# Router products inside the norm, two norms in one pass, and a quarter of the shared expert after the gathered ones

## The edit

In `norm_transpose` the second pass is dropped: with `twice`, the square root is taken of var·(1+eps) + eps², which is the product of both norms' roots. The router's products move from the two expert functions into `norm_transpose`, four for each block, the products of a block behind the turning of the next. In `capacity_block` three blocks of the shared expert stand ahead of the experts and the fourth behind them, with VectorE making its hidden tiles; the inversion moves up by one job and is split among its products; three gathers are issued in a row. In `routed_experts` the gates are copied in four pieces instead of two, the first gate product waits for two of them, and the exponentials come one step later.

```diff
 def norm_transpose(...)
-    rounds = 2 if twice else 1
+    scale, offset = (1.0 + EPS, EPS * EPS) if twice else (1.0, EPS)
...
-            for r in range(rounds):
-                ...
-                        nc.vector.tensor_scalar(ve[:, b, :], mv[:, b % 2, :, 1], EPS, None, ALU.add)...
+                    nc.vector.tensor_scalar(ve[:, b, :], mv[:, b % 2, :, 1], scale, offset, ALU.mult, ALU.add)...
...
         def _(act):
-                    nc.scalar.activation(dst, tp[:, b, :], ACT.Identity, bias=shift, scale=gain)
+                    nc.scalar.activation(dst, tp[:, b, :], ACT.Identity, bias=shift, scale=gain).then_inc(entered.sem, 1)
...
         def _(pe):
+            def score(b):
+                pe.wait_ge(entered.sem, entered.at(b + 1))
+                for t in range(b * TPB, (b + 1) * TPB):
+                    ins = nc.tensor.matmul(logits[:, t, 0:Wr.shape[1]], xnT[:, t * P:(t + 1) * P], Wr[:, :], start=True, stop=True)
+                if b == B - 1:
+                    ins.then_inc(S["have"].sem, 1)
+
             for b in range(B):
...
                 ins.then_inc(turned.sem, 1)
+                if logits is not None and b:
+                    score(b - 1)
+            if logits is not None:
+                score(B - 1)
...
 def routed_experts(...)
-            for n in range(NT):
-                ins = nc.tensor.matmul(logits[:, n, 0:EX], xnT[:, n * P:(n + 1) * P], Wr[:, 0:EX], start=True, stop=True)
-            ins.then_inc(have.sem, 1)
...
-            pe.wait_ge(gates_ready.sem, gates_ready.at(1))
             for f in range(FT):
+                pe.wait_ge(gates_ready.sem, gates_ready.at(2 if f == 0 else 4))
...
-                if f == 4:
+                if f == 5:
...
-            for h in range(2):
-                ins = nc.scalar.activation(gateT[:, h * 1024:(h + 1) * 1024], gp[0:96, h, :], ACT.Copy)
-            ins.then_inc(gates_ready.sem, 1)
+            for h in range(4):
+                nc.scalar.activation(gateT[:, h * T:(h + 1) * T], gp[0:96, h // 2, (h % 2) * T:(h % 2 + 1) * T], ACT.Copy).then_inc(gates_ready.sem, 1)
...
 def capacity_block(...)
-    jobs = [("shared", c) for c in range(B)] + [("expert", e) for e in range(E)]
-    SHARED = B * FT
+    FRONT = B - 1
+    jobs = [("shared", c) for c in range(FRONT)] + [("expert", e) for e in range(E)] + [("shared", FRONT)]
+    SHARED = FRONT * FT
...
         def _(pool):
+            for j in range(FRONT):
+                for f in range(FT):
+                    multiply(j, f)
+            pool.wait_ge(known.sem, known.at(1))
+            pool.wait_ge(put_in.sem, put_in.at(16 * B))
+            for e in range(3):
+                fetch(e)
+            pool.wait_ge(targets.sem, targets.at(1))
+            pool.wait_ge(outbox_zeroed, 16 * OUT_PIECES)
             for j, (kind, e) in enumerate(jobs):
...
+                if kind == "expert":
+                    if e and e + 2 < E:
                         fetch(e + 2)
                     put(j, e)
...
         def _(pe):
-            for n in range(NT):
-                ins = nc.tensor.matmul(logits[:, n, 0:E], xnT[:, n * P:(n + 1) * P], Wr[:, :], start=True, stop=True)
-            ins.then_inc(have.sem, 1)
...
-                    if f == 1 and j >= 1 and not (kind == "expert" and i == 0):
+                    if j > FRONT and kind == "shared":
+                        if f == 0:
+                            down_products(j - 1)
+                    elif f == 1 and j >= 1 and not (kind == "expert" and i == 0):
                         down_products(j - 1)
-                    if j == 3 and f == 0:
-                        for piece in range(4):
-                            invert(piece)
+                    if j == FRONT - 1 and f == 1:
+                        invert(0)
+                    if j == FRONT - 1 and f == 2:
+                        invert(1)
+                        invert(2)
+                    if j == FRONT - 1 and f == 3:
+                        invert(3)
...
         def _(act):
-                    if j == 1 and f == 0:
+                    if j == 0 and f == 3:
                         act.wait_ge(expd.sem, expd.at(1))
                         nc.scalar.activation(ex[:, :], ex[:, :], ACT.Exp).then_inc(expd.sem, 1)
...
         def _(dve):
+                w = width[kind]
...
-                    nc.vector.tensor_tensor(hid[:, j % 2, f, 0:CAP], sg[:, u % 2, 0:CAP], pu[:, u % 2, 0:CAP], ALU.mult).then_inc(hidden.sem, 1)
-                    if f == 1 and i >= 1:
+                    nc.vector.tensor_tensor(hid[:, j % 2, f, 0:w], sg[:, u % 2, 0:w], pu[:, u % 2, 0:w], ALU.mult).then_inc(hidden.sem, 1)
+                    if f == 1 and j > FRONT:
                         take(j - 1)
```

More of the change, by code:

```diff
@@ L100, in stand_alone, with norm_transpose @@
     engine.sem_inc(signal.sem, 1)
-def norm_transpose(nc, S, X, xnT, ident, twice=False, gain=None, shift=None, xn=None):
-    rounds = 2 if twice else 1
+def norm_transpose(nc, S, X, xnT, ident, twice=False, gain=None, shift=None, xn=None, logits=None, Wr=None):
+    scale, offset = (1.0 + EPS, EPS * EPS) if twice else (1.0, EPS)
     with ExitStack() as ctx:
@@ L113, in norm_transpose, with normalise @@
         var_ready, std_ready, norm_ready, turned = S["var"], S["std"], S["norm"], S["turned"]
-        rs_ready, pool_norm = S["centred"], S["squared"]
+        rs_ready, pool_norm, entered = S["centred"], S["squared"], S["x_entered"]
         block = ctx.enter_context(nc.Block())
-        def source(r):
-            return X if r == 0 else xn
-        def normalise(engine, r, b, tiles):
+        def normalise(engine, b, tiles):
             for t in tiles:
-                ins = engine.tensor_scalar(xn[:, b * TPB + t, :], source(r)[:, b * TPB + t, :],
+                ins = engine.tensor_scalar(xn[:, b * TPB + t, :], X[:, b * TPB + t, :],
                                            mv[:, b % 2, t, 0:1], rs[:, b, t:t + 1], ALU.subtract, ALU.mult)
@@ new lines, in _ @@
+            for step in range(B + 1):
+                b, done = step, step - 1
+                if b < B:
+                    for t in range(TPB):
+                        ins = nc.vector.bn_stats(stats[:, b % 2, t, :], X[:, b * TPB + t, :])
+                    counted = own.mark(ins)
+                if step:
+                    dve.wait_ge(std_ready.sem, std_ready.at(done + 1))
+                    nc.vector.reciprocal(rs[:, done, :], sd[:, done, :]).then_inc(rs_ready.sem, 1)
+                if b < B:
+                    own.until(counted)
+                    if b >= 2:
+                        dve.wait_ge(pool_norm.sem, pool_norm.at(b - 1))
+                    for t in range(TPB):
+                        ins = nc.vector.bn_aggr(mv[:, b % 2, t, :], stats[:, b % 2, t, :])
+                    counted = own.mark(ins)
+                if step:
+                    dve.wait_ge(rs_ready.sem, rs_ready.at(done + 1))
+                    normalise(nc.vector, done, range(TPB - POOL_TILES)).then_inc(norm_ready.sem, 1)
+                if b < B:
+                    own.until(counted)
+                    nc.vector.tensor_scalar(ve[:, b, :], mv[:, b % 2, :, 1], scale, offset, ALU.mult, ALU.add).then_inc(var_ready.sem, 1)
@@ L162, in _ @@
         def _(pool):
[L163 to L167, removed]
+            for b in range(B):
+                pool.wait_ge(rs_ready.sem, rs_ready.at(b + 1))
+                normalise(nc.gpsimd, b, range(TPB - POOL_TILES, TPB)).then_inc(pool_norm.sem, 1)
         @block.scalar
         def _(act):
[L171 to L174, removed]
+            for b in range(B):
+                act.wait_ge(var_ready.sem, var_ready.at(b + 1))
+                nc.scalar.activation(sd[:, b, :], ve[:, b, :], ACT.Sqrt).then_inc(std_ready.sem, 1)
             for b in range(B):
@@ L178, in _ @@
                 if gain is None:
-                    nc.scalar.activation(dst, tp[:, b, :], ACT.Copy)
+                    nc.scalar.activation(dst, tp[:, b, :], ACT.Copy).then_inc(entered.sem, 1)
                 else:
-                    nc.scalar.activation(dst, tp[:, b, :], ACT.Identity, bias=shift, scale=gain)
+                    nc.scalar.activation(dst, tp[:, b, :], ACT.Identity, bias=shift, scale=gain).then_inc(entered.sem, 1)
         @block.tensor
         def _(pe):
+            def score(b):
[4 more added lines that the diff above has]
+                    ins.then_inc(S["have"].sem, 1)
             for b in range(B):
-                pe.wait_ge(norm_ready.sem, norm_ready.at((rounds - 1) * B + b + 1))
-                pe.wait_ge(pool_norm.sem, pool_norm.at((rounds - 1) * B + b + 1))
+                pe.wait_ge(norm_ready.sem, norm_ready.at(b + 1))
+                pe.wait_ge(pool_norm.sem, pool_norm.at(b + 1))
                 for t in range(TPB):
@@ L190, in _ @@
                 ins.then_inc(turned.sem, 1)
+                if logits is not None and b:
+                    score(b - 1)
+            if logits is not None:
```

(44 more changed lines are left out.)

## The computation

```python
def _L0_ffn_ref(x, ln_g, ln_b, Wr, W1, W3, W2, W1s, W3s, W2s):   # called as x + ffn(_layernorm(x), ...)
    h = _layernorm(x, ln_g, ln_b).reshape(Tn, D)                 # so the norm is taken twice
    logits = h @ Wr
    top_vals, top_idx = jax.lax.top_k(logits, TOP_K)
    gates = jax.nn.softmax(top_vals, axis=-1)
    ...
    keep = pos < CAPACITY
    xe = jnp.zeros((E_ROUTED, CAPACITY, D)).at[idx, pos_c].set(h[tok], mode='drop')
    a = jnp.einsum('ecd,edf->ecf', xe, W1)
    b = jnp.einsum('ecd,edf->ecf', xe, W3)
    ye = jnp.einsum('ecf,efd->ecd', jax.nn.silu(a) * b, W2)
    ...                                                          # routed: gated rows added back per token
    shared = jax.nn.silu(h @ W1s) * (h @ W3s) @ W2s
    return routed + shared

def _L1_ffn_ref(x, gate_w, w_gate, w_up, w_down, sw_gate, sw_up, sw_down, shared_gate_w):
    probs = jax.nn.softmax(x @ gate_w.T); topk_w, topk_i = jax.lax.top_k(probs, 2)
    ...                                                          # combine: normed top-2 weights per token
    out = einsum('te,eth->th', combine, einsum('eti,eih->eth', silu(g) * u, w_down))
    return out + sigmoid(x @ shared_gate_w.T) * so
```

## Baseline

| | us |
|---|---|
| median of three runs | 1771.84 (1765.41 to 1775.71) |
| profiled execution, its own time | 1765.23 |
| its span | 1763.4 |
| TensorE matmul busy | 1411.8 (80%) |
| VectorE busy | 1029.0 (58%) |
| ScalarE busy | 644.1 (37%) |
| GpSimd busy | 419.2 (24%) |

### Its profile

How to read it: one execution, slowest core, us unless ns; L and a number is a source line. 1 busy time by engine, 2 the same in 40 slices (tenths; PEclk the granted TensorE clock), 3 DMA queues, 4 the chain that set the end, 5 groups by cost and what they waited for, 6 DMA issues and landing times. The chain is left out here.

```text
span 1763.4 us, 21997 instructions
## 1 busy us (share of the span) xinstructions
PE 1411.8 (80%) x7738; PEld 790.6 (45%) x7738; DVE 1029.0 (58%) x2102; ACT 644.1 (37%) x1378; POOL 419.2 (24%) x378
## 2 busy tenths in 40 slices
PE   2368778769938984987489999997899958958998
PEld 1113223346623433665256666667444425644443
DVE  3468778573336884622579889881344446632544
ACT  1524334432213432422157677671412212214121
POOL 3112222235521001455044434330300000113000
PEclk9569899968978985899689999999799978968999
DMA  1421020040132215011211111101000020020000
GB/s 47 89 56 28 11 38 2 31 185 13 31 98 85 76 54 210 6 28 38 93 36 26 31 25 31 30 21 45 19 0 1 0 69 1 1 63 1 1 0 24
DMA packets 46089, 72.41 MB, mean 41 GB/s; under 512 B 10857, under 2 KB 27850, under 8 KB 45218
## 3 DMA queue, kind: packets, MB, share of 16 engines
q1 hardware_dynamic: 43298, 65.86, 13.2%
q0 software_dynamic: 2688, 5.21, 1.0%
HBM read 48.47 MB, written 14.29 MB: 36 GB/s over the span
## 5 line engine op out<-in xcount | busy, mean ns | idle before, releaser
L189 PE MATMUL tp<-ident,xn 128*128 128x128 f32 x128 | 35.6, 433 | 161.0 <-DVE xn L122 161.0
L2298 ACT ACTIVATE pt<-st 128x512 f32<-128x512 f32 (+1 forms) x192 | 90.3, 522 | 130.1 <-PE st L2209 79.9
L1858 ACT ACTIVATE prob<-sc,nmax 128x512 f32<-128x512 f32 (+3 forms) x256 | 131.8, 526 | 13.1 <-DVE nmax L1907 13.0
L1919 DVE TENSOR_SCALAR prob<-prob,inv 128x512 f32<-128x512 f32 (+3 forms) x256 | 126.6, 547 | 3.4
L1907 DVE TENSOR_REDUCE nmax<-sc 128x2 f32<-128x1024 f32 (+3 forms) x128 | 102.5, 821 | 34.6 <-PE sc L1809 34.3
L442 DVE TENSOR_TENSOR su<-sg,pu 128x512 f32<-128x512 f32 x78 | 53.6, 687 | 115.5 <-ACT sg L381 115.5
L313 PE MATMUL po<-hid,Wd 128*128 128x512 f32 x208 | 110.6, 614 | 8.9 <-DVE hid L446 7.6
L1868 ACT ACTIVATE probT<-tp 128x1024 f32<-128x1024 f32 (+1 forms) x96 | 84.7, 882 | 86.5 <-PE tp L1819 86.5
L302 PE MATMUL pa<-xnT,Wg 128*128 (+1 forms) x208 | 109.5, 609 | 4.1 <-ACT su L368 4.1
L2362 POOL TENSOR_TENSOR pt<-pt,weight 128x256 f32<-128x256 f32 x64 | 67.1, 1050 | 191.2 <-ACT pt L2298 191.2
L303 PE MATMUL pu<-xnT,Wu 128*128 (+1 forms) x208 | 108.0, 601 | 0.0
(11 more groups left out here) (351 smaller groups left out, 2897.7 us busy)
## 6 DMA issues: line engine op xcount, KB each, us to landing
vb<-v_rows SPq DMA_DIRECT2D x32, 256.0 KB, 5.3
shifted<-plain SPq DMA_DIRECT2D x128, 64.0 KB
Wg<-in_ff_wg SPq DMA_DIRECT2D x2, 2048.0 KB
Wu<-in_ff_wu SPq DMA_DIRECT2D x2, 2048.0 KB
Wd<-in_ff_wd SPq DMA_DIRECT2D x2, 2048.0 KB
outbox<-zeros SPq DMA_DIRECT2D x8, 512.0 KB, 5.2
back<-outbox SPq DMA_DIRECT2D x8, 512.0 KB, 5.8
qs<-parts_q SPq DMA_DIRECT2D x48, 64.0 KB
```

Source lines behind the costliest of these rows:

```text
L1858: ins = nc.scalar.activation(prob[:, s % 3, e, at:at + w], sc[:, s % 2, e, at:at + w], ACT.Exp, bias=nmax[:, s % 3, e, i:i + 1], accum_out ...
L1919: ins = nc.vector.tensor_scalar(p, p, inv[:, s % 3, e, i:i + 1], None, ALU.mult)
L2298: nc.scalar.activation(pt[:, p % 2, e, u * T:u * T + w], st[:, n % 3, 0:w], ACT.Exp).then_inc(expd.sem, 1)
```

## On the chip

Run time went down by 2.7%.

The changed kernel takes 1723.64 us (median of four runs, 1715.54 to 1727.39), beside 1770.38 for the kernel before: a ratio of 0.973, interval 0.968 to 0.978. The forecast had 1737, with 1726 as its low end.

What follows compares the result with a forecast made beforehand. TensorE and the chains feeding it were taken to set the pace; two capacity layers each saving 9.1 us (norm) and 8.4 us (quarter and inversion), 35 us in all, gave 1737 us, range 1726 to 1749.

Steps and rivals of the forecast that it cites:

- The norm's second pass: Norm ahead of each capacity layer: dropping one pass, all on the path, saves 9.1 us a layer; weights don't hold it up.
- The router's products inside the norm: All four layers: first product still waits for ScalarE's copies after all four square roots, so the gain is 0.
- The gates copied in four pieces: Gates by chunk: first gate product 0.8 us earlier, mostly lost on the second, so 0.
- The inversion: Capacity layers, ahead of the first gather: ends 1.7 us sooner, within the 12.2 us cut before the first expert's turn.
- The wait for the first gather: Inversion to first expert's turn: 7.9 us, from 1.4 to start, 3.9 of descriptors and 2.6 landing.
- The quarter behind the experts: End of each capacity layer: 6.9 us of up products delay the read-back by 3.8 us; net -8.4 a layer with the -12.2.
- The experts' own stretch: Seven gathered experts in each capacity layer: given no term of change, 8.1 us each.
- The rival that a wait of some 4 us for the gather would leave all seven experts at half clock: Capacity layers: TensorE's lower clock doubles the experts' 8.1 us each, about 1850 us; chance of slower 0.03.

## Review

### Why the prediction was too high

The time fell from 1770.38 to 1723.64 us, a ratio of 0.973 (0.968 to 0.978). The forecast, 1737 us with a range down to 1726, had the direction and missed the size: the time lies 2.4 us below the range. The two capacity layers gave 42 us and not 35. The medians differ by 46.7 us, the two profiled executions by 40.7; where the other 6 us are, no trace shows. The four runs of each kernel spread over 10 and 12 us.

The main cause is that a capacity layer lost work, slow products and waits in four places of its path, 21 us a layer: a norm's pass of 9.2 us; some 5.9 us by inverting the ranking earlier, in pieces between large products, where TensorE kept its full clock; some 5.9 us by putting the last quarter of the shared expert behind the experts; and 0.8 us by the router. They add up to 21.8, against 21.0 measured together; the experts' stretch, which took some 59.5 us in some layers and some 61 in others, is of the size to make that difference, though no run shows that it does.

- **The norm's second pass, forecast at -9.1 us a layer: right.** With the one-pass norm alone on the kernel before, the way from the first statistics to the first shared product fell from 27.5 to 18.3 us, and the whole took 1741.25 us beside 1767.64. The weights' transfers did not hold the products up.
- **The router's products inside the norm, forecast at 0: right to a microsecond.** ScalarE copies a turned block only after the fourth square root, so the products cannot start sooner than about 1 us after it, and the later blocks' turns then stand between them. With the products put back behind the norm this stretch took 18.3 us instead of 17.4. Moving 7 us of products into a phase in which TensorE looked idle bought 0.8.
- **The gates copied in four pieces, forecast at 0: right, though by a gain and a loss that cancel.** The gated layers took 192.8 and 189.1 us, after 192.8 and 188.3. In both, the shared products began 0.8 us sooner, and the first product with the gates came 2.5 us behind the gates' turn instead of 3.3, as forecast. But behind a wait of 2.05 us for ScalarE's copies, which both kernels have, the next pair of up products took 2.08 and 1.60 us, at a clock of 0.51 and 0.55, where it had taken 1.12 and 1.13 at 1.00. That loss was in no term of the forecast, and no run shows why the clock fell there.
- **The inversion, forecast to end 1.7 us sooner, the time of the one up product that no longer stands ahead of it: wrong, and the step that failed.** It ends 5.4 us sooner (37.4 us after the first product, 42.8 before). The forecast carried over the 10.53 us that the 64 short products had taken; but in the kernel before the granted clock fell from 1.00 to 0.50 within them, the two levels of 2.4 and 1.2 GHz, and the up products behind them ran at 0.51 as well. Split among up products they kept 1.00 and took 7.4, which is 3.1 of the 3.7 us that the forecast missed here. The clock stood in the trace before: an up pair behind the inversion took 2.05 us, the others 1.02.

  With the old order and only the inversion moved up and split, the layers took 158.6 us, beside 164.5. There the first expert's turn came 6.5 us sooner, 3.0 by the 64 products, 1.8 by the up products behind them and 1.6 by the last down products ahead of that turn, each faster by its clock; no wait was shorter. Joined in one run in the new order, the products took 9.4 and 8.9 us and the clock fell to 0.50 again, yet the layer rose by only 1.5: the clock fell later in the run, and the slow products behind it lay in the wait for the gather. How much of the 5.9 the split gives and how much the earlier place, no run parts in the old order. The Trainium skill, in "TensorE: Matmul & The Clock Gate", part 1, tells of the same two levels, with activity as what lifts the lower one. The rows here agree on the levels and on the rise, from 0.51 to 1.00 behind the larger up products at 423.3 us of the kernel before; they also show the fall in a stretch in which the engine was busy all the time.
- **The wait for the first gather, forecast at 7.9 us behind the inversion: right, with some luck.** It was 7.4 to 7.5. In the first capacity layer the first descriptor was issued 2.0 us behind the inversion and not 1.4, the three took 3.9 us as forecast, and the rows had landed 1.6 us after the third and not 2.6: two errors that offset each other.
- **The quarter behind the experts, forecast to lengthen the tail by 3.8 us: right.** The tail grew from 20.4 to 24.0 and 24.8 us; the way from the inversion to the first expert's turn fell by 11. Moving the quarter alone, with the inversion early and in pieces on both sides, was worth 158.6 - 152.7 = 5.9 us a layer.
- **The experts' own stretch, forecast unchanged: 1.7 us longer.** The fourth expert waits 2.5 us for its gather in both kernels; in the changed one the clock then fell to 0.51 for about 3 us. The new order isn't needed for it: the one-pass norm alone, with the old order, had the same 61 us. But all six layers measured with the quarter at the end had it, and three of the eight with the quarter in front. What decides in which runs the clock falls there was not tried.
- **The rival that a wait of some 4 us for the gather would leave all seven experts at half clock did not come.** Such a wait wasn't there either: TensorE stood 0.9 us for the third block's hidden tiles, ran its down products in 5.47 us at a lower clock, and stood 1.1 us for the gather. The experts' products ran at 1.00 from 414 us up to the fourth expert's wait.

The range failed in two ways. Its low end stood 11 us below the likeliest time, while the inversion alone was mis-sized by 3.7 us a layer; and it left little for the scatter of the layers that the change doesn't touch, of which one, the first attention layer, took 319.8 to 334.8 us in the profiled executions.

### What to carry to other kernels

When work is moved, price it at the clock it will run at, not at the duration it has: here a stretch of short matmuls, behind which an up pair took twice its usual time, was slow by its clock, and it was faster between large products. Work that fills an engine's wait pays only if what it needs is there during the wait; look for the last thing it depends on before counting the idle time as room. And a part of the work on which nothing else waits can be kept for the end, where the last scatter covers some of it: here it made the tail 3 to 4 us longer and the way to the first expert 10 us shorter.

### What the runs showed of the hardware

The granted TensorE clock fell to one half while the engine was busy in every moment of the stretch, in 64 products of 42 columns with a weight load each. In which product it fell differed: the same code took 10.53, 10.05, 10.76, 7.78, 10.44 and 10.46 us in six layers of the three kernels that have the old order. In pieces between up products it took 7.42 us in each of the six layers so arranged.

The second surprise is a wait of 2.5 us for a gather, the fourth expert's, after which the clock stayed at full speed in the kernel before and fell in the changed one. The timeline and the clock of the changed kernel, and below them the clock of the kernel before in the 4 us behind the same wait:

```profile
436.95 0.86 PE L576 MATMUL tp<-ident,xs 128*128 128x128 f32 x3 [2.52 <-DMA xs<-rows_in,row_in]
437.60 1.43 PE L591 MATMUL pa<-xsT,Wg 128*128 128x366 f32 x2
```

```profile
434.00:437.00 3.00, 0.48 (x3) 0.05 (x1) 0.54 (x1) 0.48 (x1) 2.30 (x3) 1.00 0.27 45
437.00:440.00 3.00, 3.00 (x7) 1.95 (x8) 0.00 (x0) 0.66 (x1) 2.08 (x4) 0.51 0.13 41
```

```profile
463.00:467.00 4.00, 4.00 (x15) 2.33 (x14) 1.07 (x2) 1.61 (x3) 3.05 (x3) 1.00 0.18 51
```

A pair of up products took 1.43 us here, and 0.78 in the other experts. The gated layers show it too: behind a wait of 2.05 us for ScalarE, in both kernels, the clock stayed at 1.00 in the kernel before and fell to 0.51 and 0.55 in the changed one.
